# Latent attention: keys folded into the query weights, and scores made of one product per sequence

**Profile.** How to read it: one execution, slowest core, us unless ns; L and a number is a source line. 1 busy time by engine, 2 the same in 40 slices (tenths; PEclk the granted TensorE clock), 3 DMA queues, 4 the chain that set the end, 5 groups by cost and what they waited for, 6 DMA issues and landing times.

```text
span 219.3 us, 4959 instructions; the slowest of 8 cores (217.7 to 219.3 us)
## 1 busy us (share of the span) xinstructions
PE 197.7 (90%) x1869; PEld 151.4 (69%) x1869; DVE 171.1 (78%) x401; ACT 124.8 (57%) x298; POOL 62.1 (28%) x90
## 2 busy tenths in 40 slices
PE   0179999999899997999999999999898999999993
PEld 0135779885358474988888888886455759878781
DVE  2599739897857779969888789866888678798884
ACT  2566385444576165888887887644259212355472
POOL 4107069001051301435444343442131010352100
PEclk9999999999999999999999999999999999999999
DMA  6999799982004803998999970000000000000001
GB/s 145 193 199 197 162 279 288 319 300 79 0 0 124 214 4 79 269 305 259 294 325 290 321 208 36 1 3 0 0 0 0 3 0 4 0 3 0 0 3 48
DMA packets 14392, 27.15 MB, mean 124 GB/s; under 512 B 2528, under 2 KB 7456, under 8 KB 13856
## 3 DMA queue, kind: packets, MB, share of 16 engines
q1 hardware_dynamic: 14080, 25.78, 42.1%
q10 hardware_dynamic: 288, 1.05, 1.7%
HBM read 26.56 MB, written 0.26 MB: 122 GB/s over the span
## 4 chain that ended last, share of the span: by engine, by line
PE 61%; DVE 20%; ACT 5%; issue 4%; DMA 4%; POOL 3%; SPq 1%; POOLq 0%; DVEq 0%; ACTq 0%
PE PS L614 18%; PE PS L640 9%; PE PS L364 4%; DMA wreg<-l0w_dram 4%; PE PS L377 4%; PE PS L721 3%; PE PS L407 3%; PE PS L414 2%; PE PS L676 2%; PE PS L490 2%; PE PS L480 2%; PE PS L729 2%; PE PS L400 2%; PE PS L517 2%; DVE E L1252 2%
## 5 line engine op out<-in xcount | busy, mean ns | idle before, releaser
L614 PE MATMUL PS<-xT_hi,wreg 128*128 128x256 f16 x264 | 48.3, 273 | 0.0
L1206 POOL TENSOR_TENSOR hid<-hid 128x256 f16<-128x256 f32 x33 | 28.2, 856 | 46.6 <-ACT hid L811 46.6
L614 PE MATMUL PS<-xT_lo,wreg 128*128 128x256 f16 x132 | 36.0, 273 | 0.0
L1261 DVE SCALAR_TENSOR_TENSOR wreg<-stage,wreg 128x768 f16<-128x768 f32 x33 | 31.1, 949 | 0.0
L377 PE MATMUL PS<-zeros 128*128 128x512 bf16 x97 | 29.5, 393 | 0.0
L640 PE MATMUL PS<-wreg,hid 128*128 128x256 f16 x198 | 27.2, 273 | 0.9 <-ACT hid L811 0.5
L614 PEld LDWEIGHTS PS<-xT_hi,wreg 128*128 128x128 f16 x264 | 25.8, 98 | 3.1 <-issue 0.2
L811 ACT ACTIVATE wreg<-stage 128x768 f16<-128x768 f32 x33 | 27.3, 836 | 0.1
L811 ACT ACTIVATE hid<-hid 128x256 f16<-128x256 f32 (+1 forms) x41 | 16.2, 395 | 12.3 <-DVE hid L1548 11.4
L1543 DVE SCALAR_TENSOR_TENSOR hid<-PS,hid 128x256 f32<-128x256 f32 x33 | 13.9, 422 | 10.5 <-ACT hid L1020 10.3
L640 PEld LDWEIGHTS PS<-wreg,hid 128*128 128x128 f16 x198 | 19.0, 98 | 4.1 <-POOL hid L1206 1.0
(11 more groups left out here) (219 smaller groups left out, 399.7 us busy)
## 6 DMA issues: line engine op xcount, KB each, us to landing
stage<-experts_dram SPq DMA_DIRECT2D x33, 384.0 KB, 5.8
wreg<-ffn_w_dram SPq DMA_DIRECT2D x6, 384.0 KB, 6.0
wreg<-wq_dram SPq DMA_DIRECT2D x2, 1024.0 KB, 9.8
wreg<-woT_dram SPq DMA_DIRECT2D x2, 1024.0 KB, 15.9
wreg<-l0w_dram SPq DMA_DIRECT2D x4, 256.0 KB, 7.5
wreg<-wkcqT_dram SPq DMA_DIRECT2D x8, 128.0 KB, 4.6
kq<-picks_dram ACTq DMA_DIRECT2D x2, 512.0 KB, 5.5
wreg<-wqrT_dram SPq DMA_DIRECT2D x4, 192.0 KB, 6.5
```

The source lines that it names most:

```text
L614: last = pe.matmul(ps_gu[s][:, TOK * h:TOK * h + TOK], w16[:, w + off:w + off + P], xT[:, c], start=(k == 0), stop=(k == 5))
L1206: pool.tensor_tensor(b_lo[p % 2], b_h[p % 2], b_hi[p % 2], ALU.subtract).then_inc(S.h_lo, 1)
L1261: dve.scalar_tensor_tensor(w16[:, w + WCOLS:w + 2 * WCOLS], stage[:, p % STAGES], WSCALE, w16[:, w:w + WCOLS], ALU.mult, ALU.subtract).the ...
```

**Starting point.**

- time, median of 3: 221.75 us
- the profiled execution: 221.14 us
- its span on the slowest core: 219.3 us (217.7 to 219.3 over the cores)
- granted TensorE clock: 0.996 to 1.000
- PE / DVE / ACT / POOL busy: 197.7 / 171.1 / 124.8 / 62.1 us
- by line on the chain that ended last: PE L614 18%, PE L640 9%, PE L377 4%, PE L721 3%, PE L729 2%

**Reference program.**

```python
x = x + _L0_attn_ref(...)      # quantized attention
x = x + _L0_xattn_ref(...)     # cross attention to ctx_512
x = x + _L0_ffn_ref(...)       # 64 experts, top 8
x = x + _L1_attn_ref(_layernorm(x), w_project, w_out)          # causal, 16 heads
x = x + _L1_xattn_ref(_layernorm(x), ctx_512, Wq, w_kc_q, w_kc_kv, W_qr, W_kr, Wo)
x = x + _L1_ffn_ref(...)       # float8 weights, I = 768

def _L1_xattn_ref(hidden_q, kv_c, Wq, w_kc_q, w_kc_kv, W_qr, W_kr, Wo):   # H, K, D_C, D_CQ, R = 16, 128, 64, 192, 64
    q_hk = (hidden_q @ Wq.T).reshape(b, s, H, K)
    q_big = jnp.einsum('bshk,hkq->bshq', q_hk, w_kc_q)
    kv_rope = kv_c * cos[None] + _rotate_half(kv_c) * sin[None]
    q_r = jnp.einsum('bshq,hqr->bhsr', q_big, W_qr)
    k_r = jnp.einsum('bld,hdr->bhlr', kv_rope, W_kr)
    scores = jnp.einsum('bhsr,bhlr->bhsl', q_r, k_r)
    attn = jax.nn.softmax(scores, axis=-1)
    ctx_c = jnp.einsum('bhsl,bld->bhsd', attn, kv_rope)
    ctx_lat = jnp.einsum('bhsd,hkd->bshk', ctx_c, w_kc_kv)
    return ctx_lat.reshape(b, s, H * K) @ Wo.T
```

**Patch.** The rotated context, transposed for all four sequences of the core (`ctxT`, 64 x 256), is multiplied with `A_w` ahead of the latent layer. That gives `AK`, for each sequence a matrix of 256 x 1,024 that takes a token straight to its scores of all heads. `folded_keys` makes it in eight steps of four matmuls, and `copy_keys` takes each step out of PSUM with two copies of 128 x 512: one step before the last experts' output product, three before the causal layer's first transposes, four spread over the causal layer. `latent_queries` and its copies are gone; `latent_scores` is now four matmuls of 512 columns for each tile and half. After them the halves of the two tiles are interleaved on TensorE and ScalarE; VectorE keeps its order. `WARM1` asks for fewer zero matmuls, and rounding pieces 22 to 25 move from ahead of the latent scores to behind them (`ROUND`).

```diff
+KEY_SLOT = STEP_SLOT + FCHUNKS
+KEY_BANKS = ((4, 5), (2, 3), (4, 5), (2, 3), (4, 5), (4, 5), (4, 5), (6, 7))
+KEY_STEPS = dict(last=1, xT=4, probs=5, y=6, q_xT=7, q=8)
-ROUND = dict(xT=10, v=(14, 14), probs=16, y=18, q_xT=26, probs1=32, stats0=33, norm0=35, add=36)
+ROUND = dict(xT=10, v=(14, 14), probs=16, y=18, q_xT=22, probs1=28, stats0=31, norm0=34, add=36)
-WARM1 = dict(xT=24, qkv=2, scores=2, probs=(4, 4, 3, 0), yT=7, out=3, q_xT=20, q=3, lprobs=(2, 2, 0, 0), m_xT=20, ffn=5)
+WARM1 = dict(xT=12, qkv=2, scores=0, probs=(0, 0, 0, 0), yT=0, out=3, q_xT=4, q=0, lprobs=(2, 2, 0, 0), m_xT=20, ffn=5)
...
-LATENT_AT = (9, 12, 19, 22)
+LATENT_AT = (9, 12, 19)
...
-        A_w = sb("A_w", [P, DC, 1024])
+        A_w = sb("A_w", [P, 8, D])
...
+        ctxT = kvd[0][:, 0].rearrange("p b n -> p (b n)")
+        AK = wreg[:, WCOLS * KEY_SLOT:WCOLS * KEY_SLOT + DC * 4 * 1024].rearrange("p (c s n) -> p c s n", c=DC, s=4)
...
                     for j in range(2):
-                        for c in range(DC):
-                            last = pe.matmul(PS[:, bank, P * c + 64 * j:P * c + 64 * j + 64], staged["wq"][:, 2 * m + j, P * c:P * c + P],
-                                             fold_t[m][:, 64 * j:64 * j + 64], start=True, stop=True)
+                        last = pe.matmul(PS[64 * j:64 * j + 64, bank, 0:D], fold_t[m][:, 64 * j:64 * j + 64], staged["wq"][:, 2 * m + j], start=True, stop=True)
                 if what == "n":
...
+            keyed = [0]
+
+            def folded_keys(to):
+                while keyed[0] < KEY_STEPS[to]:
+                    n = keyed[0]
+                    keyed[0] += 1
+                    if n == 0:
+                        pe.wait_ge(S.l_keys, 1)
+                    before = [k for k in range(n) if KEY_BANKS[k] == KEY_BANKS[n]]
+                    if before:
+                        pe.wait_ge(S.l_ak, 2 * before[-1] + 2)
+                    elif KEY_BANKS[n] != (6, 7):
+                        pe.wait_ge(S.h32, PAIRS - 1)
+                    for i in range(2):
+                        for j in range(2):
+                            last = pe.matmul(PS[:, KEY_BANKS[n][j], D * i:D * i + D], A_w[64 * j:64 * j + 64, 2 * (n // 2) + i, P * (n % 2):P * (n % 2) + P],
+                                             ctxT[64 * j:64 * j + 64], start=True, stop=True)
+                    last.then_inc(S.l_ak_ps, 1)
...
                     routing_in(p + 2)
+                if p == PAIRS - 1:
+                    folded_keys("last")
                 expert_out(p)
                 if p == 1:
...
-            pe.wait_ge(S.l1_loaded, 16 * 4)
-            keep_warm(WARM1["xT"], 5)
-            for u in TILE:
+            folded_keys("xT")
+            keep_warm(WARM1["xT"], 0)
+            for u in TILE:
+                if u:
+                    pe.wait_ge(S.l_ak, 2 * KEY_STEPS["xT"])
                 pe.wait_ge(S.a_xn, TILES + u + 1)
                 transposes(psW[u], chunks(xn[u], 2)).then_inc(S.a_xT_ps, 1)
...
-            keep_warm(WARM1["qkv"], 5)
+            keep_warm(WARM1["qkv"], 7)
+            pe.wait_ge(S.l1_loaded, 16 * 4)
...
-            keep_warm(WARM1["scores"], 5)
+            keep_warm(WARM1["scores"], 7)
             causal_scores(1)
             for u, h in HALVES:
-                keep_warm(WARM1["probs"][2 * u + h], 5)
+                if (u, h) == (1, 0):
+                    folded_keys("probs")
+                keep_warm(WARM1["probs"][2 * u + h], 7)
                 probs_T(u, h, S.a_sub, count(1, u, h), S.a_pt_ps)
             attend(0, 1, vbc, HD + 1)
...
-            keep_warm(WARM1["yT"], 5)
+            folded_keys("y")
+            keep_warm(WARM1["yT"], 1)
             for u in TILE:
...
-            keep_warm(WARM1["q_xT"], 5)
+            folded_keys("q_xT")
+            folded_keys("q")
+            keep_warm(WARM1["q_xT"], 2)
             for u in TILE:
                 pe.wait_ge(S.x_xn, TILES + u + 1)
                 transposes(psW[u], chunks(xn[u], 2)).then_inc(S.x_qT_ps, 1)
-            def latent_queries(u, h):
+            def latent_scores(u, r):
                 pe.wait_ge(S.x_qT, TILES + u + 1)
-                for m in range(4 * h, 4 * h + 4):
-                    for c in range(DC):
-                        last = pe.matmul(psW[u][:, P * m:P * m + P], A_w[:, c, P * m:P * m + P], opT[u][:, c], start=(c == 0), stop=(c == DC - 1))
-                last.then_inc(S.l_q_ps, 1)
-
-            def latent_scores(u, h):
-                pe.wait_ge(S.l_keys, u + 1)
-                pe.wait_ge(S.l_q, count(0, u, h))
-                for m in range(4 * h, 4 * h + 4):
+                pe.wait_ge(S.l_ak, len(KEY_BANKS) * (r + 1))
+                for c in range(DC):
                     for b in range(2):
-                        last = pe.matmul(psW[u][64 * b:64 * b + 64, P * m:P * m + P], kq[u][:, P * m + 64 * b:P * m + 64 * b + 64], kvd[u][:, 0, b], start=True, stop=True)
+                        last = pe.matmul(psW[u][64 * b:64 * b + 64, 512 * r:512 * r + 512], opT[u][:, c, 64 * b:64 * b + 64],
+                                         AK[:, c, 2 * u + b, 512 * r:512 * r + 512], start=(c == 0), stop=(c == DC - 1))
                 last.then_inc(S.l_s_ps, 1)
 
-            keep_warm(WARM1["q"], 5)
-            for h in range(2):
-                latent_queries(0, h)
-            for h in range(2):
-                latent_scores(0, h)
-                latent_queries(1, h)
-            for h in range(2):
-                latent_scores(1, h)
-
-            def latent_probs_T(u):
-                for h in range(2):
-                    keep_warm(WARM1["lprobs"][2 * u + h], 5)
-                    probs_T(u, h, S.l_p, count(0, u, h), S.l_pt_ps)
-
-            def latent_context(u):
+            def latent_probs_T(u, h):
+                keep_warm(WARM1["lprobs"][2 * u + h], 7)
+                probs_T(u, h, S.l_p, count(0, u, h), S.l_pt_ps)
+
+            def latent_context(u, h):
                 pe.wait_ge(S.l_vals, u + 1)
-                for h in range(2):
-                    pe.wait_ge(S.l_pt, count(0, u, h))
-                    for b in range(2):
-                        last = pe.matmul(psW[u].rearrange("p (m q) -> p m q", q=P)[:, 4 * h:4 * h + 4, 64 * b:64 * b + 64], kvd[u][:, 1, b],
-                                         PT[u][:, 4 * h:4 * h + 4, 64 * b:64 * b + 64], start=True, stop=True)
-                    last.then_inc(S.l_cT_ps, 1)
+                pe.wait_ge(S.l_pt, count(0, u, h))
+                for b in range(2):
+                    last = pe.matmul(psW[u].rearrange("p (m q) -> p m q", q=P)[:, 4 * h:4 * h + 4, 64 * b:64 * b + 64], kvd[u][:, 1, b],
+                                     PT[u][:, 4 * h:4 * h + 4, 64 * b:64 * b + 64], start=True, stop=True)
+                last.then_inc(S.l_cT_ps, 1)
...
 
-            latent_probs_T(0)
-            latent_context(0)
+            keep_warm(WARM1["q"], 7)
+            latent_scores(0, 0)
+            latent_scores(0, 1)
+            latent_scores(1, 0)
+            latent_probs_T(0, 0)
+            latent_scores(1, 1)
+            latent_context(0, 0)
+            latent_probs_T(0, 1)
             latent_out(0, 0)
-            latent_probs_T(1)
+            latent_context(0, 1)
+            latent_probs_T(1, 0)
             latent_out(0, 1)
-            latent_context(1)
+            latent_probs_T(1, 1)
+            latent_context(1, 0)
+            latent_context(1, 1)
             def ffn_T(u):
...
                     else:
-                        act.wait_ge(S.l_kvT_ps, u + 1)
-                        for b in range(2):
-                            for j in range(2):
-                                last = copy(kvd[u][64 * j:64 * j + 64, 0, b, 64 * j:64 * j + 64], ps_kv[u][64 * j:64 * j + 64, 64 * b:64 * b + 64])
-                        last.then_inc(S.l_keys, 1)
+                        act.wait_ge(S.l_kvT_ps, TILES)
+                        copy(ctxT, PS[:, 2, 0:TOK]).then_inc(S.l_keys, 1)
...
+            def copy_keys(to, j_to=2):
+                while keyed[0] < 2 * KEY_STEPS[to] - 2 + j_to:
+                    n, j = divmod(keyed[0], 2)
+                    keyed[0] += 1
+                    act.wait_ge(S.s2_done, KEY_SLOT + 11)
+                    act.wait_ge(S.l_ak_ps, n + 1)
+                    heads = AK[:, n % 2].rearrange("p s (q i j n) -> p q j i s n", q=4, i=2, j=2)[:, n // 2, j]
+                    copy(heads, PS[:, KEY_BANKS[n][j], :].rearrange("p (i s n) -> p i s n", i=2, s=4)).then_inc(S.l_ak, 1)
+
+            copy_keys("last")
+            copy_keys("xT")
+            for u in TILE:
+                opT_copy(u, S.a_xT_ps, TILES + u + 1, S.a_xT)
             act.preload_act_table(ACT.Exp)
-            for u in TILE:
-                opT_copy(u, S.a_xT_ps, TILES + u + 1, S.a_xT)
...
                 head_values(u, vbc)
             for u, h in HALVES:
+                if (u, h) == (1, 0):
+                    copy_keys("probs")
```

(61 more changed lines are left out.)

**Effect.** Slower: a run takes 0.53% more time than it did.

| | before | after |
|---|---|---|
| time, median of 12 runs each | 221.41 us | 222.41 us |
| ratio of the times | | 1.0053, 95% interval 1.0029 to 1.0077 |
| profiled execution; its span on the slowest core | 221.14; 219.3 us | 222.12; 220.3 us |
| granted clock, lowest of the 8 cores | 0.996 | 0.990 |

What follows compares the result with a forecast made beforehand. From the latent layer on, VectorE was taken to set the pace, with TensorE bounding only the stretch before its first maximum. Terms -1.4 - 0.4 + 0.95 = -0.85 us gave 220.9 us, between 219.2 and 222.6.

Steps and rivals of the forecast that it cites:

- a causal layer that starts 2.5 us late: Losing case: if the halves of the key steps do not overlap, a step takes 1.75 us; time about 223.3 us.
- the first four key steps cost 0.95 us in all: Ahead of the causal layer: experts' last product delayed 0.25 us, eight copies of some 0.6 us delay ScalarE; 0.95 us added.
- the later four steps cost nothing: Key steps spread over the causal layer: they replace zero matmuls, so they add no time.
- VectorE's idle time is what is saved, 1.4 us: Latent layer, before the add at 205.29: 0.45 us idle ahead of the first maximum plus short waits, about 1.4 us saved.
- 0.4 us in the last layer: Last layer: it may start with its operands better prepared, an estimated saving of 0.4 us.
- the four rounding pieces that only moved: Latent layer: VectorE's first maximum comes 2.1 to 2.5 us earlier, but these pieces only move behind the scores.

**Why the prediction missed.**

It forecast 220.9 us, 0.85 us faster than before; the kernel got 0.53% slower (ratio 1.0053; medians 222.41 against 221.41 us), inside the range but on the other side. It named a causal layer that starts 2.5 us late as the way to lose, if the two halves of the key steps don't overlap; they did overlap, and that is not what decided. Its 223.3 us for that case doesn't follow from its own terms either: 2.5 us in place of 0.95 gives 222.45, on top of it 223.4.

**The main cause is TensorE's clock, which the sum left out.** In 11 of 12 runs of the changed kernel at least one core had a low mean clock (0.989 to 0.991), and the profiled execution shows what that is: a stretch of 3.4 us at the start of the expert loop at the 1.2 GHz level. It happened on 24 of 96 cores, and those spanned 220.4 us, the others 218.0. (Of these 2.4 us the stretch itself is 1.66; what the rest is stays open.) As the time is that of the slowest of eight cores, one in four is enough. No core of 240 in the kernel before did so. With eight zero matmuls put into the 1.05 us wait ahead of that stretch, and nothing else, no core of 80 fell and the time was 221.18 us, ratio 0.9991 (0.9971 to 1.0010).

**Why this wait, which both kernels have.** TensorE was as busy around it before (1.35 us of 2.9) as after (1.36 us of 2.9). What visibly changed is when it comes. The weight product with `Wq` in the fold became two matmuls of 256 columns instead of four of 64: the first attention took 17.26 us instead of 18.11 (from its first maximum to the first maximum of its output), and all that follows moved ahead. The kernel before with only these products changed had the low clock on 14 of 72 cores; its full-clock cores spanned 217.6 us, those before 218.6. In the profiled executions of the kernels with this product and the wait unfilled, the cores that fell had begun the wait 65.2 to 65.7 us after the trace first shows their clock at full; those that did not, 65.8 us or later; in the kernel before all were at 66.1 or later. So equal waits end in a fall or not, and which it is goes with their place in time; that is a reading of 32 cores, five of which fell, and no run moved the wait alone. The Trainium skill, "TensorE: Matmul & The Clock Gate", section "What's actually happening", has the clock set by how busy TensorE was lately, watched by a free-running unit that doesn't start over with the kernel. The trace agrees: waits of 1.04 to 1.05 us on all eight cores of the changed kernel, and a fall on three of them. How the place in time brings the fall about was not tested further.

**Step "the first four key steps cost 0.95 us in all": mis-sized, 1.84 us.** The experts' last product came 0.38 us late instead of 0.25; a key step took 1.06 us, not 0.88 (the two halves of the rows did overlap; alone they would have taken 1.75). The causal layer's first maximum came another 1.46 us late. Zero matmuls of 1.40 us stood between the fourth key step and the transposes; without them 0.53 us came back. The remaining 0.93 us fits ScalarE, which emptied the fourth step until 157.7 us; no run took that away. The forecast had counted that step's copies, but as if they never waited for TensorE: they were shorter than it assumed (0.52 to 0.55 us, not 0.6), with idle stretches of 0.74 and 0.31 us between them.

**Step "the later four steps cost nothing": nearly.** Another 0.35 us were lost before the latent norm, 1.81 in all from the experts' add. The step ahead of the causal output took 1.06 us where zeros had taken 0.86, which is 0.20 of it.

**Step "VectorE's idle time is what is saved, 1.4 us": held, 1.61 us.** The latent layer's first maximum came 3.70 us after its norm instead of 6.29, 2.59 us earlier, and the add of tile 1 came 25.26 us after the norm instead of 26.87: the four rounding pieces that only moved took back 0.98 us, as forecast (0.7 to 1.1). With the wait filled and the pieces at their old places, ahead of the scores, the first maximum came 2.05 us later again, and on the one core with a full clock the kernel's last add 0.82 us later.

**Step "0.4 us in the last layer": failed, nothing.** From the latent add of tile 1 to the last add it takes 11.37 us in both kernels.

**Missing from the sum: the cheaper fold, -0.85 us.** It stood in the diff and was not priced. With it, a core whose clock holds gives -0.85 for the fold, +0.38 for the experts' last product and +0.20 from the experts' add to the end, together -0.27 us by the traces. The mean spans bear that out only in part: 218.28 us with the wait filled is 0.28 under the 218.56 of the kernel before, but the kernel before with its wait filled spans 218.31 too. A core whose clock falls adds 1.66 us (69.45 instead of 67.79 us through the expert loop): +1.39 us. So even without the falls the change would not have brought the 0.85 us, and what gain there is comes from a part that the forecast left out: the late start it had priced too low (0.38 and 1.81 us) is more than the 1.61 us saved behind it.

**What to carry to other kernels.**

A saving ahead of a short wait of TensorE can cost more than it brings, as here, where 0.85 us saved came with clock falls of 1.66 us on a quarter of the cores; with eight cores and the slowest counting, one core in four decides nearly every run. Read the granted clock of every core of every run before looking for a slow instruction, and fill short waits with zero matmuls, in both kernels, before judging a change. Zero matmuls run in order with the rest: the twelve left ahead of the causal layer filled a wait before; behind new work they stood in the way of the transposes and cost 0.53 us. With them gone, the copy behind the transposes still waited until 157.7 us for ScalarE, which was emptying PSUM.

**What the hardware showed that was not expected.**

- After a wait of TensorE of 1.04 us at the start of the expert loop and one of 0.33 us a microsecond later, the clock of the changed kernel was granted at the 1.2 GHz level on a quarter of the cores. On core 3 that stretch lasted from 86.4 to 89.9 us and cost 1.66 us.
- With the rounding pieces at their old places, two cores of one execution had the same idle stretch in the latent layer (1.47 and 1.40 us of work in 3.8) and were granted 0.50 and 1.00 after it.
- Four 32-bit matmuls of 64 columns with all 128 weight columns cost TensorE more than two of 256 columns on the two halves of the array: over the eight steps of the fold 8.1 against 5.0 us busy, 0.85 us of it on the path.
